# Graph network on one Trainium2 core: the message layers reduce the products of four columns in one VectorE instruction

## The chip, the cores and the metric

The kernel runs on one core of a Trainium2 chip. The metric is device time in microseconds (us) of one execution; less is better.

## The reference, cut to what matters

A graph with 3125 nodes of 16 features and 103125 edges, sorted by destination, goes through four networks. The change touches only the second (`_L1_gnn_ref`), which has four layers:

```python
w = _kernel_net(edge_attr, kW1, kb1, kW2, kb2, kW3, kb3).reshape(-1, LATENT, LATENT)   # a 16x16 matrix per edge
for i in range(DEPTH):                                      # DEPTH = 4
    msg = jnp.einsum('ei,eio->eo', nodes[src], w)           # per edge: a row of 16 times its 16x16 matrix
    agg = jax.ops.segment_sum(msg, dst, num_segments=n)
    agg = agg * inv_deg
    nodes = jax.nn.gelu(agg + nodes @ root_W[i] + root_b[i])
```

Here `_kernel_net` is two gelu layers of width 128 and a linear layer `h @ kW3 + kb3` of width 256. Everything is float32.

## The kernel before, in words

**Tiling.** The edges lie as 128 partitions x 806 columns. A layer works through 31 chunks (`NCH`) of 26 columns (`CH`), that is 13 pairs of columns (`PAIRS`). `over_chunks` writes out the first two and the last three chunks and runs the others in a hardware loop of two chunks a turn. Each engine has its own queue of instructions; they meet through semaphores only.

**A chunk of a message layer** (kind `"mlp"`), by engines:

- SyncE loads the chunk's hidden activations `h2s` (computed once, kept in DRAM), the source indices and the index rows for picking, and stores the scanned rows of an earlier chunk.
- GpSimd gathers the source rows of 15 of the 26 columns from the node table with indirect DMAs (L735). The rows of the other 11 columns are picked by TensorE with one-hot matrices (L1101, a tile of 15 small matmuls per column) and put in place by VectorE in `keep` (L1639, L1646).
- ScalarE puts the bias of the edge matrices into the PSUM bank of each pair (L914, `bias_out`) for pairs 2 to 12. Between these copies it makes the one-hot matrices for a chunk two ahead (L836 and L843) and copies the last chunk's scanned rows out (L906).
- TensorE adds `h2 @ kW3` into that bank (L1150, four matmul instructions a column pair), two pairs, then two pick tiles, then two pairs and so on. For pairs 0 and 1 it writes the bias itself (L1137).
- VectorE multiplies the bank, 128 x 512 values (2 columns x 16 outputs x 16 inputs), by the gathered rows (L1727) into a buffer `prod`, and sums over the 16 inputs (L1734) into `scan_in`. After the 13 pairs come `keep` for the next chunk, the scan over equal destinations (L1769), the carry (L1771), one one-hot matrix (`make_last_hot`, L1589) and the scan flags of the next chunk (L1712).

**What sets the order around the change.** There are four PSUM banks for the pairs (`W_RING = 4`, `ring`, `ago`). A bank is free again when the product that read it is done: for pairs 4 and up, ScalarE's bias copy for pair i waits for the product of pair i - 4 (`prod_done`), TensorE's matmuls wait for that copy (`bias_in`), VectorE's product waits for the matmuls (`w_ready`). The reduction frees only the `prod` buffer (`reduced`), of which there are three, used in turn. VectorE's order is written out: the product of pair i, then the reduction of pair i - 1.

Of the kernel before, what the change touches and what calls it, by code (L numbers as in the profile page):

```python
# [18 lines left out]
ALU = mybir.AluOpType  # L19
ACT = mybir.ActivationFunctionType  # L20
AX_X = mybir.AxisListType.X

P = 128
# [5 lines left out]
CH = 26  # L29
NCH = COLS // CH  # L30
HALF = NCH // 2
PAIRS = CH // 2
REL = 8
KD = 128
DEPTH = 4
# [11 lines left out]
CC = 256  # L47
# [43 lines left out]
OWN_BIAS = (0, 1)  # L91
ACT_BIAS = [i for i in range(PAIRS) if i not in OWN_BIAS]
W_BANKS = (0, 1, 4, 5)
# [3 lines left out]
def ring(size, s, i):  # L97

    while i < 0:
        i, s = i + PAIRS, 1 - s  # L100
    return (i + s * (PAIRS % size)) % size

# [13 lines left out]
def half(k):  # L116

    return k // 2
# [15 lines left out]
def build(nc, x, src, srcT, dst, ends, etype, eaT, efT, W1, b1, W2, b2, Wfc, bfc, kW1, kb1, kW2, kb2, kW3, kb3,  # L134
          rootW, rootb, RW1, Rroot1, Rb1, RW2, Rroot2, Rb2, Wm, bm, Wa, ba, out, upto=9):
    with ExitStack() as ctx:
# [11 lines left out]
        table32 = dram("table32", [N, 32])  # L148
        rel32 = dram("rel32", [N * REL, 32])
        rel16 = dram("rel16", [N * REL, 16])  # L150
        sums16 = dram("sums16", [P * COLS + 1, 16])
# [6 lines left out]
        rel_index = dram("rel_index", [P, COLS], I32)  # L158
        rel_hot = dram("rel_hot", [P, NCH * RP * REL], BF16)
        ea_parts = dram("ea_parts", [K9, COLS * P], BF16)  # L160
# [44 lines left out]
        def carve(parts, *shape, dt=F32):  # L205
            n = 1
            for d in shape:
                n *= d
            full = n
            if dt in (BF16, F16):  # L210
                n = (n + 1) // 2
            v = arena[0:parts, at[0]:at[0] + n]
            at[0] += n
            assert at[0] <= limit[0], at[0]
            if dt != F32:
                v = v.bitcast(dt)
                v = v[:, 0:full]
            if len(shape) == 2:
                v = v.rearrange("p (a b) -> p a b", a=shape[0])
            if len(shape) == 3:  # L220
                v = v.rearrange("p (a b c) -> p a b c", a=shape[0], b=shape[1])
            return v
# [17 lines left out]
        kept = [carve(P, 480) for _ in range(2)]  # L240
        feat = carve(NP, NT, 48)
        shared = at[0]
        prod = [carve(P, 2, CC) for _ in range(3)]
        agg = carve(P, NT, 32)
        tmp = carve(NP, NT, 48)
        turned_at = at[0]
# [4 lines left out]
        at[0] = turned_at  # L251
        by_rel = [carve(P, RP, REL * 16) for _ in range(2)]
        assert at[0] <= off_at
# [206 lines left out]
        def groups_before(st):  # L460
            return NCH * sum(PICK.get(STAGES[i][0], (0, 0))[1] for i in range(st))
# [26 lines left out]
        def _(sp):  # L488
# [45 lines left out]
            for st, (name, C, kind) in enumerate(STAGES[:upto]):  # L534
# [64 lines left out]
                def body(k, s):  # L599
# [11 lines left out]
                    if st == 0 and (not known(k) or k >= 2):  # L611

                        sp.wait_ge(h1_ready, k * PAIRS - PAIRS)
                    if kind == "mlp":

                        if not known(k) or k >= 2:
                            sp.wait_ge(w_ready, k * PAIRS + (NCH * PAIRS * (st - 2) - PAIRS))
                        elif st > 2:
                            sp.wait_ge(w_ready, NCH * PAIRS * (st - 2))
                        elif k == 0:  # L620
# [727 lines left out]
        def _(dve):  # L1348
            v = nc.vector
# [251 lines left out]
            def edge_sums(st, C, kind):  # L1601
# [5 lines left out]
                sin3, sfl3, sout3 = (a.rearrange("p (c u) -> p c u", u=CH + 1) for a in (sin, sfl, sout))  # L1607
                q0 = NCH * PAIRS * (st - 2)
# [96 lines left out]
                def body(k, s):  # L1705
                    r = rows[s].rearrange("p a b -> p (a b)")[:, 0:CH * C].rearrange("p (u c) -> p u c", c=C)
                    o = scanned_rows[s].rearrange("p a b -> p (a b)")[:, 0:CH * C].rearrange("p (u c) -> p u c", c=C)
                    flags = notstart[:, :].rearrange("p (k u) -> p k u", u=CH)[:, k, :]

                    if not isinstance(k, int) or k0 + k >= 1:  # L1710
                        dve.wait_ge(scanned, k + k0)
                    v.tensor_scalar(sfl3[:, :, 1:CH + 1], flags.unsqueeze(1).broadcast_to([P, C, CH]), 1.0, None,  # L1712
                                    ALU.mult).then_inc(flags_made, 1)
                    if kind == "mlp":
                        dve.wait_ge(gathered[s], half(k) * (16 * D) + (gb[s] + 16 * D))
                        if m:

                            dve.wait_ge(kept_rows, k * groups + (groups_before(st) + groups))
                        for i in range(PAIRS + 1):
                            if i < PAIRS:  # L1720
                                q = k * PAIRS + i

                                dve.wait_ge(w_ready, q + (q0 + 1))

                                if i >= 3:
                                    dve.wait_ge(reduced, q + (q0 - 2))
                                v.tensor_tensor(prod[i % 3].rearrange("p t (o i) -> p t o i", o=16),  # L1727
                                                ps[:, W_BANKS[ring(W_RING, s, i)], :].rearrange("p (t o i) -> p t o i", t=2, o=16),
                                                r[:, 2 * i:2 * i + 2, :].unsqueeze(2).broadcast_to([P, 2, 16, 16]),
                                                ALU.mult).then_inc(prod_done, 1)  # L1730
                            if i:
                                q = k * PAIRS + i - 1
                                dve.wait_ge(prod_done, q + (q0 + 1))
                                v.tensor_reduce(sin3[:, :, 2 * i - 1:2 * i + 1].rearrange("p o t -> p t o"),  # L1734
                                                prod[(i - 1) % 3].rearrange("p t (o i) -> p t o i", o=16), AX_X, ALU.add)\
                                    .then_inc(reduced, 1)

                        if not known(k) or k + 1 < NCH:
                            keep(k + 1, 1 - s)
                        dve.wait_ge(reduced, k * PAIRS + (q0 + PAIRS))  # L1740
                    else:
                        dve.wait_ge(gathered[s], half(k) * (16 * D) + (gb[s] + 16 * D))
                        if m and kind == "plain":

                            dve.wait_ge(kept_rows, k * groups + (groups_before(st) + groups))
                        to = sin3[:, :, 1:CH + 1].rearrange("p c u -> p u c")
                        if kind == "weighted":
                            w = weight[:, :].rearrange("p (k u) -> p k u", u=CH)[:, k, :]
                            if CP == 32:
                                sift(k, s)  # L1750
                                dve.wait_ge(edge_sifted, k * 3 + 3)
                                v.tensor_tensor(to, r, w.unsqueeze(2).broadcast_to([P, CH, C]), ALU.mult).then_inc(rows_taken, 1)
                            else:
                                v.tensor_tensor(to[:, 0:D, :], r[:, 0:D, :], w[:, 0:D].unsqueeze(2).broadcast_to([P, D, C]), ALU.mult)\
                                    .then_inc(rows_taken, 1)

                                dve.wait_ge(edge_made, k * 4 + 4)
                                v.tensor_tensor(to[:, D:CH, :], ps[:, 6 + s, 0:m * C].rearrange("p (u c) -> p u c", c=C),
                                                w[:, D:CH].unsqueeze(2).broadcast_to([P, m, C]), ALU.mult).then_inc(edges_taken, 1)
                                dve.wait_ge(edges_taken, k + 1)  # L1760
                        else:
                            v.tensor_copy(to, r).then_inc(rows_taken, 1)
                        dve.wait_ge(rows_taken, k + (NCH * taken + 1))
                    dve.wait_ge(flags_made, k + (k0 + 1))
                    dve.wait_ge(carried, k + (k0 + st + 1))

                    if not isinstance(k, int) or k0 + k >= 1:
                        dve.wait_ge(rows_scanned, k + k0)
                    v.tensor_tensor_scan(sout, sfl, sin, 0.0, ALU.mult, ALU.add).then_inc(scanned, 1)  # L1769
                    dve.wait_ge(scanned, k + (k0 + 1))  # L1770
                    v.tensor_copy(sin3[:, :, 0:1], sout3[:, :, CH:CH + 1]).then_inc(carried, 1)  # L1771
                    if kind == "mlp":
                        return

                    sb0 = 16 * ((HALF + 1) if s == 0 else HALF) * st
                    if not isinstance(k, int) or k >= 2 or st:
                        dve.wait_ge(stored[s], half(k) * 16 + sb0)
                    v.tensor_copy(o, sout3[:, :, 1:CH + 1].rearrange("p c u -> p u c")).then_inc(rows_scanned, 1)
# [52 lines left out]
            for d in range(DEPTH):  # L1831
                st = 2 + d
# [237 lines left out]
```

## Time and profile before

| | |
|---|---|
| median of 3 runs | 7766.22 us (7764.2 to 7766.62) |
| profiled execution, its own time | 7763.14 us |
| its span in the profile | 7761.3 us |
| mean granted TensorE clock | 0.89 of full speed |
| busy: TensorE, VectorE, GpSimd, ScalarE | 6323.3, 6123.4, 5364.6, 2987.7 us |

The span is from the first to the last instruction that the profiler recorded in one execution; the run's time holds a little more. Busy time of an engine leaves out its waits. A line such as L1727 is a line of the kernel as printed above. In rows that give idle time, the name behind the arrow is what the engine waited for. The four message layers run from about 1440 to 4200 us of the span.

### The profile page before, as it was taken

To read this page: it belongs to the slowest core of one execution; us is meant where nothing else is said; L and a number is where in the kernel's file an instruction comes from. 1 tells how busy PE (TensorE), PEld (TensorE's weight loads), DVE (VectorE), ACT (ScalarE), POOL (GpSimd) and SP (SyncE) were. 2 spreads that over 40 slices of the span, in tenths; PEclk is the share of its full clock that TensorE was granted. 3 is DMA by queue.
4 is the path that set the end of the run, shared out by engine and by line. 5 is a ranking of instruction groups with operands and counts; after the bars stand their busy time and mean duration, and the time that the engine had idled before them with its cause. 6 is when DMAs were issued, how large, how long until landed. Compare 5 with 4: busy or idle time off the path is not lost.

```text
span 7761.3 us, 159575 instructions
## 1 busy us (share of the span) xinstructions
PE 6323.3 (81%) x57231; PEld 4630.8 (60%) x57231; DVE 6123.4 (79%) x10291; ACT 2987.7 (38%) x4196; POOL 5364.6 (69%) x5031
## 2 busy tenths in 40 slices
PE   0999799799799979988997888667768888888883
PEld 0666799677677767776776877666633333333331
DVE  8444588699799969996997666455569999999998
ACT  1565000688688868877884000000001111111112
POOL 1777577667577757767774777677767777777773
PEclk9999799799899989998998666677779999899996
DMA  4554222333333323333333222211124444444444
GB/s 148 144 157 154 47 69 67 87 115 119 91 106 121 112 82 121 112 100 103 114 114 88 54 50 54 40 31 29 27 74 165 165 174 174 173 167 165 165 166 162
DMA packets 357647, 854.91 MB, mean 110 GB/s; under 512 B 170693, under 2 KB 273067, under 8 KB 320487
## 3 DMA queue, kind: packets, MB, share of 16 engines
q1 hardware_dynamic: 201463, 737.15, 26.6%
q0 software_dynamic: 151552, 62.66, 6.8%
q10 hardware_dynamic: 4464, 52.82, 1.6%
q8 instruction: 109, 1.79, 0.1%
q14 instruction: 59, 0.48, 0.0%
HBM read 396.10 MB, written 456.18 MB: 110 GB/s over the span
## 4 chain that ended last, share of the span: by engine, by line
DVE 30%; issue 26%; POOL 20%; PE 15%; ACT 6%; DMA 2%; DVEq 1%; SPq 0%; ACTq 0%; POOLq 0%
POOL arena L735 17%; PE ps L1101 8%; DVE arena L1898 5%; DVE arena L1932 5%; PE ps L1150 4%; DVE arena L1727 3%; ACT ps L914 3%; DVE arena L1946 3%; DVE arena L1734 3%; POOL arena L748 2%; ACT arena L836 2%; DVE arena L1923 2%; DVE arena L1639 2%; DVE arena L1769 2%; PE ps L1048 1%
## 5 line engine op out<-in xcount | busy, mean ns | idle before, releaser
L735 POOL DMA_INDIRECT arena<-table,index x2635 | 2581.2, 980 | 941.5 <-issue 750.5
L1101 PE MATMUL ps<-arena 128*128 128x80 bf16 (+1 forms) x42780 | 2225.8, 216 | 118.1 <-DVE arena L1582 81.0
L1101 PEld LDWEIGHTS ps<-arena 128*128 128x128 bf16 x42780 | 2139.2, 103 | 289.0 <-issue 94.7
L1150 PE MATMUL ps<-kW3s,arena 128*128 128x256 f32 x6448 | 1669.3, 395 | 150.5 <-ACT ps L914 145.5
L771 POOL DMA_INDIRECT arena<-table,index x806 | 1424.3, 1767 | 273.6 <-issue 239.0
L1150 PEld LDWEIGHTS ps<-kW3s,arena 128*128 128x128 f32 x6448 | 1140.9, 190 | 416.2 <-ACT ps L914 264.7
L735 POOL DMA_INDIRECT arena<-rel,index x961 | 1012.3, 1053 | 351.0 <-issue 279.8
L1727 DVE TENSOR_TENSOR arena<-ps,arena 128x512 f32<-128x512 f32 x1612 | 1084.5, 679 | 86.9 <-PE ps L1150 86.9
L1301 PE MATMUL ps<-arena 128*128 128x512 f32 x1612 | 856.2, 689 | 323.9 <-DVE arena L1887 281.2
L1734 DVE TENSOR_REDUCE arena<-arena 128x32 f32<-128x512 f32 x1612 | 1077.5, 675 | 0.0
L836 ACT ACTIVATE arena<-arena,neg_lanes 128x1408 bf16<-128x1408 f16 x496 | 722.7, 1459 | 649.0 <-DMA arena<-pick_index 535.2
L914 ACT ACTIVATE ps<-bias_rows 128x512 f32<-128x512 f32 x1364 | 789.4, 584 | 397.5 <-DVE arena L1727 369.6
L986 ACT ACTIVATE arena<-ps 128x256 f32<-128x256 f32 x434 | 245.9, 566 | 1685.3 <-PE ps L1315 1685.3
L1301 PEld LDWEIGHTS ps<-arena 128*128 128x128 f32 x1612 | 348.4, 222 | 821.0 <-issue 424.7
L843 ACT ACTIVATE arena<-arena 128x1408 bf16<-128x1408 bf16 x496 | 674.4, 1361 | 0.0
L1639 DVE TENSOR_TENSOR arena<-ps,pick_mask 128x480 f32<-128x480 f32 (+1 forms) x620 | 377.4, 635 | 360.5 <-PE ps L1101 342.9
L1887 DVE TENSOR_TENSOR arena<-ps,arena 128x512 f32<-128x512 f32 x806 | 546.1, 684 | 16.6 <-PE ps L1301 9.8
L1932 DVE SCALAR_TENSOR_TENSOR arena<-arena 128x512 f32<-128x512 f32 x744 | 552.3, 742 | 2.6
L1314 PE MATMUL ps<-arena,ident 128*128 128x256 f32 x868 | 448.9, 599 | 54.0 <-DVE arena L1923 16.4
L1315 PE MATMUL ps<-arena,neg_ident 128*128 128x256 f32 x868 | 418.3, 563 | 0.0
L1582 DVE TENSOR_SCALAR arena<-arena,lanes 128x1536 bf16<-128x1536 f16 (+2 forms) x620 | 364.2, 652 | 52.0 <-DMA arena<-pick_index 52.0
L1898 DVE SCALAR_TENSOR_TENSOR arena<-arena 128x256 f32<-128x256 f32 x806 | 383.8, 476 | 6.5
(309 smaller groups left out, 5695.6 us busy)
## 6 DMA issues: line engine op xcount, KB each, us to landing
arena<-h_dram SPq DMA_DIRECT2D x124, 1664.0 KB
sum_rows<-arena SPq DMA_DIRECT2D x62, 3328.0 KB, 11.2
peak_rows<-arena SPq DMA_DIRECT2D x62, 1664.0 KB, 12.9
arena<-table,index POOLq DMA_INDIRECT x3441, 5.7
h_dram<-arena ACTq DMA_DIRECT2D x31, 1664.0 KB
arena<-pick_index SPq DMA_DIRECT2D x124, 352.0 KB
sums<-arena SPq DMA_DIRECT2D x186, 208.0 KB
sums<-arena SPq DMA_DIRECT2D x62, 416.0 KB
```

The source lines that it names most:

```text
L735: nc.gpsimd.indirect_dma_start(r[:, u * C:(u + 1) * C], None, tables[st], bass.IndirectOffsetOnAxis(index[:, s, u:u + 1], 0))\
L771: nc.gpsimd.indirect_dma_start(xrows[s][:, u * 16:(u + 1) * 16], None, table16, bass.IndirectOffsetOnAxis(index3[:, s, u:u + 1], 0)).then_ ...
L836: nc.scalar.activation(far_off[near % 2][:, 0:m * P], pick_in[s][:, 0:m * P], ACT.Abs, bias=neg_lanes[:, near:near + 1]).then_inc(off_made, 1)
L843: nc.scalar.activation(hot[s][:, near - 1, 0:m * P], far_off[(near - 1) % 2][:, 0:m * P], ACT.Relu, bias=1.0, scale=-1.0).then_inc(hot_mad ...
L914: nc.scalar.activation(ps[:, W_BANKS[ring(W_RING, s, i)], :], bias_rows[:, :, :].rearrange("p a b -> p (a b)"), ACT.Copy).then_inc(bias_in, 1)
L1101: mm = nc.tensor.matmul(to, hot[s][:, near, c * P:(c + 1) * P], part[:, near, :], start=(near == 0 and q == 0), stop=(near == NEAR - 1 and ...
L1150: m = nc.tensor.matmul(ps[:, b, j * CC:(j + 1) * CC], h2s[s][:, (2 * i + j) * P:(2 * i + j + 1) * P], kW3s[:, :], start=False, stop=(j == ...
L1301: nc.tensor.matmul(ps[:, u % RING, :], efTs[s][:, u * P:(u + 1) * P], Wcat.rearrange("p a b -> p (a b)"), start=True, stop=True).then_inc( ...
L1727: v.tensor_tensor(prod[i % 3].rearrange("p t (o i) -> p t o i", o=16), ps[:, W_BANKS[ring(W_RING, s, i)], :].rearrange("p (t o i) -> p t o ...
L1734: v.tensor_reduce(sin3[:, :, 2 * i - 1:2 * i + 1].rearrange("p o t -> p t o"), prod[(i - 1) % 3].rearrange("p t (o i) -> p t o i", o=16), ...
L1898: v.scalar_tensor_tensor(out=peak[s][:, u, :], in0=before, scalar=flag3[s][:, 1, u:u + 1], in1=vals[s][:, u, 0:CC], op0=ALU.add, op1=ALU.m ...
L1932: v.scalar_tensor_tensor(out=vals[s][:, u, :], in0=vals[s][:, u - 1, :], scalar=flag3[s][:, 0, u:u + 1], in1=vals[s][:, u, :], op0=ALU.mul ...
```

## The change

The products keep their size of one pair each, but write into the halves of a buffer of four columns, and one reduction sums a whole buffer: two pairs, 128 x 1024 values. A chunk has 13 pairs, so it has six such reductions and one of a single pair (`FOURS` = 7). The buffers become two of four columns in place of three of two. The reduction that follows an even product takes the two pairs before it.

```diff
+FOURS = (PAIRS + 1) // 2
...
-        prod = [carve(P, 2, CC) for _ in range(3)]
+        prod = [carve(P, 4, CC) for _ in range(2)]
...
+                        f0 = NCH * FOURS * (st - 2)
                         for i in range(PAIRS + 1):
                             if i < PAIRS:
                                 q = k * PAIRS + i
 
                                 dve.wait_ge(w_ready, q + (q0 + 1))
 
-                                if i >= 3:
-                                    dve.wait_ge(reduced, q + (q0 - 2))
-                                v.tensor_tensor(prod[i % 3].rearrange("p t (o i) -> p t o i", o=16),
+                                j = i // 2
+                                if j >= 2 and i % 2 == 0:
+                                    dve.wait_ge(reduced, k * FOURS + (f0 + j - 1))
+                                v.tensor_tensor(prod[j % 2][:, 2 * (i % 2):2 * (i % 2) + 2, :].rearrange("p t (o i) -> p t o i", o=16),
                                                 ps[:, W_BANKS[ring(W_RING, s, i)], :].rearrange("p (t o i) -> p t o i", t=2, o=16),
                                                 r[:, 2 * i:2 * i + 2, :].unsqueeze(2).broadcast_to([P, 2, 16, 16]),
                                                 ALU.mult).then_inc(prod_done, 1)
-                            if i:
-                                q = k * PAIRS + i - 1
-                                dve.wait_ge(prod_done, q + (q0 + 1))
-                                v.tensor_reduce(sin3[:, :, 2 * i - 1:2 * i + 1].rearrange("p o t -> p t o"),
-                                                prod[(i - 1) % 3].rearrange("p t (o i) -> p t o i", o=16), AX_X, ALU.add)\
+                            if i and i % 2 == 0 or i == PAIRS:
+                                j = (i - 1) // 2
+                                n = min(4, CH - 4 * j)
+                                dve.wait_ge(prod_done, k * PAIRS + (q0 + min(2 * j + 2, PAIRS)))
+                                v.tensor_reduce(sin3[:, :, 4 * j + 1:4 * j + n + 1].rearrange("p o t -> p t o"),
+                                                prod[j % 2][:, 0:n, :].rearrange("p t (o i) -> p t o i", o=16), AX_X, ALU.add)\
                                     .then_inc(reduced, 1)
 
                         if not known(k) or k + 1 < NCH:
                             keep(k + 1, 1 - s)
-                        dve.wait_ge(reduced, k * PAIRS + (q0 + PAIRS))
+                        dve.wait_ge(reduced, k * FOURS + (f0 + FOURS))
```

## Rows read from the trace of the kernel before

**Rows 1.** The page: busy us and share by engine; costliest groups (busy, mean ns, idle before).

```profile
PE 6323.3 (81%) x57231; PEld 4630.8 (60%) x57231; DVE 6123.4 (79%) x10291; ACT 2987.7 (38%) x4196; POOL 5364.6 (69%) x5031
...
L1727 DVE TENSOR_TENSOR arena<-ps,arena 128x512 f32<-128x512 f32 x1612 | 1084.5, 679 | 86.9 <-PE ps L1150 86.9
...
L1734 DVE TENSOR_REDUCE arena<-arena 128x32 f32<-128x512 f32 x1612 | 1077.5, 675 | 0.0
```

**Rows 2.** Busy time by stage: a stretch inside the second message layer.

```profile
2207.00:2749.00 542.00, 499.71 (x5700) 406.10 (x5697) 514.96 (x885) 448.84 (x518) 384.45 (x438) 1.00 0.38 116
```

**Rows 3.** Timeline of VectorE, one chunk: start us, length us, line, operation.

```profile
2522.71 1.28 DVE L1727 TENSOR_TENSOR arena<-ps,arena 128x512 f32<-128x512 f32 x2
...
2531.65 0.68 DVE L1727 TENSOR_TENSOR arena<-ps,arena 128x512 f32<-128x512 f32 x1
...
2533.43 0.68 DVE L1734 TENSOR_REDUCE arena<-arena 128x32 f32<-128x512 f32 x1
2534.84 0.69 DVE L1727 TENSOR_TENSOR arena<-ps,arena 128x512 f32<-128x512 f32 x1 [0.72 <-PE ps L1150]
...
2543.45 1.28 DVE L1727 TENSOR_TENSOR arena<-ps,arena 128x512 f32<-128x512 f32 x2
```

**Rows 4.** The chain of waits in the same chunk: start us, us, what.

```profile
2522.71 1.30 DVE arena L1727 x2
...
2531.01 0.60 ACT ps L914
2531.65 1.13 PE ps L1150 x4
2532.78 1.07 PE ps L1101 x30
2533.86 0.95 PE ps L1150 x4
```

**Rows 5.** Timeline of ScalarE, same chunk: the bias copies of pairs 4 to 8.

```profile
2523.43 1.20 ACT L914 ACTIVATE ps<-bias_rows 128x512 f32<-128x512 f32 x2 [2.92 <-DVE arena L1727]
...
2525.93 0.58 ACT L914 ACTIVATE ps<-bias_rows 128x512 f32<-128x512 f32 x1
...
2527.71 0.58 ACT L914 ACTIVATE ps<-bias_rows 128x512 f32<-128x512 f32 x1
...
2529.13 0.59 ACT L914 ACTIVATE ps<-bias_rows 128x512 f32<-128x512 f32 x1
```

**Rows 6.** Timeline of TensorE: pair 8, pairs 10 and 11, the next chunk's first.

```profile
2530.38 1.10 PE L1150 MATMUL ps<-kW3s,arena 128*128 128x256 f32 x4
...
2533.69 1.97 PE L1150 MATMUL ps<-kW3s,arena 128*128 128x256 f32 x8
...
2537.60 1.99 PE L1150 MATMUL ps<-kW3s,arena 128*128 128x256 f32 x8
```

**Rows 7.** Reductions by line and shape: busy us, mean ns of one, idle before.

```profile
L1646 DVE TENSOR_REDUCE arena<-arena 128x96 f32<-128x480 f32 x496 | 311.0, 643 | 0.0
L1646 DVE TENSOR_REDUCE arena<-arena 128x80 f32<-128x400 f32 x124 | 69.3, 559 | 0.0
L1676 DVE TENSOR_REDUCE arena<-arena 128x48 f32<-128x384 f32 x93 | 47.9, 543 | 0.0
...
L2027 DVE TENSOR_REDUCE arena<-arena 125x64 f32<-125x1024 f32 x1 | 1.9, 1858 | 0.0
```

**Rows 8.** Timelines of chunk 0 (first row) and chunk 29 of the first layer.

```profile
1455.21 0.69 DVE L1727 TENSOR_TENSOR arena<-ps,arena 128x512 f32<-128x512 f32 x1 [0.40 <-PE ps L1150]
...
2044.96 1.28 DVE L1727 TENSOR_TENSOR arena<-ps,arena 128x512 f32<-128x512 f32 x2
...
2054.99 1.97 PE L1150 MATMUL ps<-kW3s,arena 128*128 128x256 f32 x8
...
2056.28 0.68 DVE L1727 TENSOR_TENSOR arena<-ps,arena 128x512 f32<-128x512 f32 x1
```

**Rows 9.** Waits, message layers: us in total, times, the longest.

```profile
DVE arena L1727 <- PE ps L1150: 86.9, 132, 0.7
```

## The prediction

> **What bounds the kernel now.** I read the page's busy shares first. VectorE and TensorE both stand near 80% of the span [rows 1], so neither is excused by its average, and the change touches only one part of the span: the four message layers. There I read the stages' busy times. In a stretch of 542 us of the second layer VectorE is busy 514.96 us, ScalarE 448.84, TensorE 499.71, at a granted clock of 1.00 [rows 2], the upper level (2.4 GHz). VectorE is nearly full, but not quite: its products L1727 waited 86.9 us for TensorE's L1150, and its reductions L1734 never waited [rows 1]. The question is where in a chunk that wait sits, because time saved ahead of a wait only makes the wait longer.
>
> The timeline of one chunk answers it [rows 3]. I call the 13 products of a chunk T0 to T12 and the reductions R0 to R12. T0 starts at 2522.71, T10 at 2534.84 after 0.72 us of idleness, the next chunk's T0 at 2543.45. Between T0 and T9, and again from T10 on, the engine enters no other wait for TensorE. So a chunk of 20.74 us is two stretches: T0 to T10, 12.13 us, which ends in a wait, and T10 to the next T0, 8.61 us, which VectorE fills alone.
>
> What sets the first stretch is in the chain of waits [rows 4]: T0 frees a PSUM bank, ScalarE works through its queue (bias copies L914, and L836, L843 and L906 between them) up to the bias copy for pair 9 at 2531.01, TensorE multiplies pair 9 (1.13), does two pick tiles (1.07), then pair 10 (0.95), and T10 starts. VectorE has only T0 and T1 in this chain: the copies for pairs 4 and 5 waited 2.92 us for T0, but the next ones, for pairs 6, 7 and 8, have no wait entered [rows 5].
>
> I checked that against the rule of the code that the copy for pair i waits for product i-4. With T8 at 2531.65 [rows 3] and two instructions of 0.595 each per pair, T2, T3, T4, T5 start at 2524.51, 2525.70, 2526.89, 2528.08 and end 0.68 later. The copies start at 2525.93, 2527.71, 2529.13 [rows 5] and 2531.01 [rows 4]: 0.7, 1.3, 1.6 and 2.3 us after what they need. ScalarE is late by its own queue, so earlier products do not bring T10 forward.
>
> **The change part by part.** The order of the instructions is what matters. Before: T0 T1 R0 T2 R1 ... T10 R9 T11 R10 T12 R11 R12. After, with R' a reduction of two pairs (1024 elements) and r one of a single pair: T0 T1 T2 R'0 T3 T4 R'1 T5 T6 R'2 T7 T8 R'3 T9 T10 R'4 T11 T12 R'5 r.
>
> *Price of an instruction.* From T8 at 2531.65 to R8 at 2533.43 three instructions pass in 1.78 us: a pitch of 0.595 for a duration of 0.675 to 0.68 [rows 1, 3]; 0.08 of each overlaps the next.
>
> *Price of R'.* None of this walk with 1024 elements is in the trace. Reductions whose inner axis is contiguous last 559 ns for 400, 643 for 480 [rows 7] and 675 for 512 [rows 1]; (643 - 559)/80 = 1.05 ns per element, and 643 + 32 x 1.05 = 677 hits the third. So 675 + 512 x 1.05 = 1.21 us long, a pitch of 1.13. From below: 384 elements last 543 ns [rows 7], which gives 132/128 = 1.03 ns per element and a pitch of 1.12. From above: no fixed cost saved, 2 x 0.595 = 1.19; and far above, L2027, 1024 elements in 1858 ns [rows 7], a pitch of 1.78. That one walks its inner axis in steps of 16 elements, L1734 does not, and L1734's own 512 lie on the contiguous line, so I take 1.13. R' saves 0.06 us over two old reductions; six per chunk, 0.36 us.
>
> The Trainium skill (Perfetto Trace Analysis, Optimizing Scalar/DVE Operations) puts the overhead of a VectorE operation on SBUF at about 60 ns and says that larger operations raise throughput if the engine is saturated; the trace agrees in size. Taken as if VectorE were saturated all chunk long, the rule gives rival A below. The same section says that where Vector is not saturated but makes others wait, it is smaller pieces that let work finish sooner; that is the direction of my forecast.
>
> *First stretch, T0 to T10.* VectorE now has 10 products and 4 R' ahead of T10: 10 x 0.595 + 4 x 1.13 = 10.47 us, where it had 10 products and 9 reductions, 11.31. T10 cannot start before 12.13 whatever VectorE does. T8 too will wait: by arithmetic it could start at 8 x 0.595 + 3 x 1.13 = 8.15, but pair 8 starts on TensorE at 2530.38, and a product starts 1.15 after its pair's first matmul (2534.84 - 2533.69) [rows 3, 6], so 8.82. R'3 and T9 then end at about 11.2, before 12.13. The 0.84 us of VectorE time gone from this stretch turn wholly into idleness; its price is nothing.
>
> *Second stretch, T10 to the next T0.* Before, R9 to R12: 4 x 0.595 = 2.38. After, R'4, R'5 and r: 2 x 1.13 + 0.595 = 2.855. The reduction of pair 8 has slipped behind T10 (+0.595), the two fused ones give back 0.12: +0.475 us per chunk. Nothing hides it: from T10 to the keep, scan and next T0 VectorE runs back to back, and ScalarE's first bias copy that matters waits for that T0 (2.92 us idle, [rows 5]). T11 comes 0.53 later against T10; the banks of the last products go to the next chunk's first pairs, which start at 2537.60 [rows 6], 5.85 us ahead of the next T0: half a microsecond there is no stall.
>
> *The new waits.* T4, T6, ... wait for R'(j-2) with a product between them, as R' waits for a product with another behind it, the spacing of now (0.595, more than the 0.08 of overlap): nothing. Two buffers of four columns do not hold a bank longer, since a bank is freed by the product, not by the reduction.
>
> *Other chunks.* Chunk 0 of a layer waits for TensorE ahead of T10 too (0.40 idle at 1455.21) [rows 8]: +0.475. The list of waits has 132 of them, 33 a layer, the longest 0.7 us [rows 9]: one of about 0.71 at T10 in each of chunks 1 to 28 (28 x 4 x 0.71 = 79.5 of the 86.9 us), the five others in chunk 0. Chunk 29 has no wait: T0 at 2044.96, T10 at 2056.28; but pair 10 starts on TensorE at 2054.99, plus 1.15 is 2056.14 [rows 8], so T10 gains only 0.14: +0.335. In chunk 30 no pick tiles are left, VectorE alone counts: -0.36.
>
> *Sum.* 29 x 0.475 + 0.335 - 0.36 = 13.75 us per layer, 55.0 us for four. The profiled execution has a span of 7761.3 and took 7763.14; +55.0 is 7818.1. The median of the runs is 7766.22, 3.1 higher, so I state 7821. By the bounds of R': 1.12 gives 29 x 0.455 + 0.315 - 0.42 = 13.1 per layer, +52; 1.19 gives 29 x 0.595 + 0.455 = 17.7, +71.
>
> **The rivals.** *A, faster: the saving is real time.* If T10 moved forward with the products, each chunk would lose 0.36 us: 124 x 0.36 = 45, so 7721. For it: VectorE is the busiest engine of the stage. Against it: the slack of 0.7 to 2.3 us at each bias copy. It decides from the point at which T10 comes 0.475 us earlier after T0.
>
> *B, no change: the stretch to T10 shrinks by about half.* If T10 came some 0.4 to 0.5 us earlier, for instance because ScalarE's queue moves quicker with earlier products, the two effects cancel: about 7766. Against it, again, that only T0 and T1 stand in its chain, and they do not move.
>
> *C, much slower: R' runs at the strided rate of L2027.* With a pitch of 1.78, T10 is at 10 x 0.595 + 4 x 1.78 = 13.07, +0.94, and the rest grows by 2 x 1.78 + 0.595 - 2.38 = 1.775: 2.7 us per chunk, 124 x 2.7 = 337, so about 8100. Against it: the walk is the one of today's L1734.
>
> **How the numbers follow.** The forecast 0.76, within it 7800 to 7838 (upper end the price 1.19; lower end a T10 that comes 0.15 us earlier, 112 x 0.15 = 17 less). A 0.12, B 0.07, C 0.03; 0.02 for a milder gain than A. To leave out no more than 2 in 10 the range reaches over B: 7750 to 7840. A change of 0.2% (15.5 us) is about the least that a measurement of this kernel tells from none. Slower 0.79, same 0.07, faster 0.14.
>
> **What would show it.** Reductions: 744 of 1024 elements at about 1.21 us and 124 of 512. T0 to T10 still 12.1 us in steady chunks; T10 to the next T0 about 0.475 longer. Products now idle twice per chunk, at T8 about 0.6 and at T10 about 0.9, in all about 175 us in place of 86.9. VectorE's busy time falls while the span grows. The prediction is wrong if T0 to T10 shortens, or if the later T10-to-T0 stretch hides the half microsecond.

## The result, and the profile after

The changed kernel takes 7838.5 us (median of 4 runs, 7836.3 to 7839.8), the kernel before 7766.1 (4 runs, 7764.2 to 7766.6): a ratio of 1.0093, 95% interval [1.0076, 1.0111], or 72.4 us more. The forecast was 55 us more, 7821, in a range of 7750 to 7840. The span of the profiled execution is 7838.0 us, 76.7 more than before; the two profiled executions lie on opposite sides of their medians.

The page of the changed kernel, its busy shares and the two groups of the change (busy us, mean ns, idle before), which answer to [rows 1]:

```profile
PE 6340.4 (81%) x57231; PEld 4633.5 (59%) x57231; DVE 6096.4 (78%) x9547; ACT 2988.9 (38%) x4196; POOL 5417.4 (69%) x5031
...
L1730 DVE TENSOR_TENSOR arena<-ps,arena 128x512 f32<-128x512 f32 x1612 | 1049.8, 681 | 184.6 <-PE ps L1151 183.1 <-issue 1.3
L1738 DVE TENSOR_REDUCE arena<-arena 128x64 f32<-128x1024 f32 x744 | 899.0, 1208 | 0.0
...
L1738 DVE TENSOR_REDUCE arena<-arena 128x32 f32<-128x512 f32 x124 | 84.1, 678 | 0.0
```

VectorE is busy 27 us less and the kernel is slower. The reductions did what was costed: 1208 ns for 1024 elements (1.21 us was worked out). The wait of the products for TensorE rose from 86.9 to 183.1 us.

The timeline of VectorE over one chunk, the one that has the same place in the loop as that of [rows 3]:

```profile
2514.82 1.88 DVE L1730 TENSOR_TENSOR arena<-ps,arena 128x512 f32<-128x512 f32 x3
...
2523.72 0.69 DVE L1730 TENSOR_TENSOR arena<-ps,arena 128x512 f32<-128x512 f32 x1 [0.65 <-PE ps L1151]
2524.33 1.21 DVE L1738 TENSOR_REDUCE arena<-arena 128x64 f32<-128x1024 f32 x1
2525.46 0.68 DVE L1730 TENSOR_TENSOR arena<-ps,arena 128x512 f32<-128x512 f32 x1
2527.02 0.69 DVE L1730 TENSOR_TENSOR arena<-ps,arena 128x512 f32<-128x512 f32 x1 [0.88 <-PE ps L1151]
2527.63 1.21 DVE L1738 TENSOR_REDUCE arena<-arena 128x64 f32<-128x1024 f32 x1
2528.75 1.30 DVE L1730 TENSOR_TENSOR arena<-ps,arena 128x512 f32<-128x512 f32 x2
2529.97 1.81 DVE L1738 TENSOR_REDUCE arena<-arena 128x64 f32<-128x1024 f32 x2
2531.68 1.13 DVE L1640 TENSOR_TENSOR arena<-ps,pick_mask 128x480 f32<-128x480 f32 x2
...
2536.20 1.87 DVE L1730 TENSOR_TENSOR arena<-ps,arena 128x512 f32<-128x512 f32 x3
```

T0 is at 2514.82, T8 waits 0.65 us, T10 waits 0.88 and starts at 2527.02, the keep (L1640) at 2531.68, the next T0 at 2536.20. So T0 to T10 is 12.20 us (12.13 before, [rows 3]), and T10 to the next T0 9.18 (8.61 before). The engine now waits twice in the first stretch, and the reduction that slipped behind T10 makes the second one longer: of the 0.57 us, 0.49 stand between T10 and the keep (4.66 for 4.17).

The timeline of TensorE in the same chunk, pairs 8 to 12, answers to [rows 6]:

```profile
2522.49 1.10 PE L1151 MATMUL ps<-kW3s,arena 128*128 128x256 f32 x4
2523.75 1.13 PE L1151 MATMUL ps<-kW3s,arena 128*128 128x256 f32 x4 [0.15 <-ACT ps L915]
2524.72 1.24 PE L1102 MATMUL ps<-arena 128*128 128x80 bf16 x30
2525.79 1.97 PE L1151 MATMUL ps<-kW3s,arena 128*128 128x256 f32 x8
2527.59 0.70 PE L1102 MATMUL ps<-arena 128*128 128x80 bf16 x15
2528.13 1.10 PE L1151 MATMUL ps<-kW3s,arena 128*128 128x256 f32 x4
```

Pair 10 starts 10.97 us after T0 (2525.79 - 2514.82), before 10.98 (2533.69 - 2522.71, [rows 3, 6]): TensorE's side of the first stretch has not moved. But T10 starts 1.23 us after its pair (2527.02 - 2525.79), where it was 1.15, and T8, which now waits as well, also 1.23 (2523.72 - 2522.49).

### The profile page after: what moved, and what is told of

Its sections match the earlier page's. It is cut to its first block, busy times and chain, and to the rows that moved or that the text cites. A ratio compares the mean times of both kernels' runs of the same rounds, so it can differ in the third digit from the quotient of the medians.

```text
span 7838.0 us, 158315 instructions
## 1 busy us (share of the span) xinstructions
PE 6340.4 (81%) x57231; PEld 4633.5 (59%) x57231; DVE 6096.4 (78%) x9547; ACT 2988.9 (38%) x4196; POOL 5417.4 (69%) x5031
## 4 chain that ended last, share of the span: by engine, by line
DVE 27%; issue 25%; POOL 18%; PE 9%; ACT 6%; DVEq 2%; DMA 1%; ACTq 0%; POOLq 0%; SPq 0%
POOL arena L736 16%; DVE arena L1902 5%; DVE arena L1936 4%; PE ps L1151 4%; DVE arena L1730 4%; DVE arena L1950 3%; PE ps L1102 3%; ACT arena L837 2%; ACT ps L915 2%; POOL arena L749 2%; DVE arena L1738 2%; DVE arena L1927 2%; DVE arena L1773 2%; DVE arena L1640 2%; DVE arena L1647 1%
## 5 line engine op out<-in xcount | busy, mean ns | idle before, releaser
L736 POOL DMA_INDIRECT arena<-table,index x2635 | 2636.6, 1001 | 947.1 <-issue 760.9
L772 POOL DMA_INDIRECT arena<-table,index x806 | 1426.0, 1769 | 274.2 <-issue 238.4
L1730 DVE TENSOR_TENSOR arena<-ps,arena 128x512 f32<-128x512 f32 x1612 | 1049.8, 681 | 184.6 <-PE ps L1151 183.1
L1738 DVE TENSOR_REDUCE arena<-arena 128x64 f32<-128x1024 f32 x868 | 972.6, 1133 | 0.0
L1640 DVE TENSOR_TENSOR arena<-ps,pick_mask 128x480 f32<-128x480 f32 (+1 forms) x620 | 377.5, 635 | 357.0 <-PE ps L1102 340.4
L1891 DVE TENSOR_TENSOR arena<-ps,arena 128x512 f32<-128x512 f32 x806 | 547.4, 685 | 17.6 <-PE ps L1302 11.4
```

The costliest lines, as they stand in the source:

```text
L736: nc.gpsimd.indirect_dma_start(r[:, u * C:(u + 1) * C], None, tables[st], bass.IndirectOffsetOnAxis(index[:, s, u:u + 1], 0))\
L772: nc.gpsimd.indirect_dma_start(xrows[s][:, u * 16:(u + 1) * 16], None, table16, bass.IndirectOffsetOnAxis(index3[:, s, u:u + 1], 0)).then_ ...
L1730: v.tensor_tensor(prod[j % 2][:, 2 * (i % 2):2 * (i % 2) + 2, :].rearrange("p t (o i) -> p t o i", o=16), ps[:, W_BANKS[ring(W_RING, s, i) ...
L1738: v.tensor_reduce(sin3[:, :, 4 * j + 1:4 * j + n + 1].rearrange("p o t -> p t o"), prod[j % 2][:, 0:n, :].rearrange("p t (o i) -> p t o i" ...
```

## The experiments

Twelve kernels ran, all timed beside the kernel before on their own chip (its median there 7761 to 7765 us). The letters T, R and R' are those of the prediction.

**1. The moved buffers.** Is the growth of the product buffers, which shifts everything behind them in SBUF, a cost?

```diff
-        prod = [carve(P, 2, CC) for _ in range(3)]
+        prod = [carve(P, 2, CC) for _ in range(4)][:3]
```

> The kernel before, with only the space of the product buffers grown from three to four pairs (the fourth is never used), so that everything behind it in SBUF moves as it does in the change. The trace after has some 4 us more ahead of the message layers and about 2 us more at layer boundaries, where the change edits nothing. If the moved layout is the cause: 7770 to 7776 us, with the same delay of about 4 us at the start of the first message layer. If it is chance from one execution to the next: 7766 within 3 us, and the delay is gone.

Measured: 7766.2 us, ratio 1.0001 [0.9992, 1.001]. The layout costs nothing that can be measured; at the start of the message layers this run was 0.8 us earlier than the kernel before, so the 4 us of the changed kernel there were chance.

**2. The order of two waits.** T10 starts 0.08 us later after its matmuls than before.

```diff
-                                dve.wait_ge(w_ready, q + (q0 + 1))
-
                                 j = i // 2
                                 if j >= 2 and i % 2 == 0:
                                     dve.wait_ge(reduced, k * FOURS + (f0 + j - 1))
+
+                                dve.wait_ge(w_ready, q + (q0 + 1))
```

> The changed kernel, with the wait for the reduction set ahead of the wait for TensorE's matmuls. In the loop's chunks T10 comes 12.20 us after T0, in the chunks written out 12.10. Theory: the value that the wait for the reduction needs is computed from the loop's register after the wait for the matmuls has ended, 0.09 us on the path. Then T10 is back at 12.10 to 12.13 us in all chunks and the time falls by 26 x 4 x 0.09 = 9 us, to about 7829. Rival: the 0.09 us has another cause: 12.20 and 7838 stay.

Measured: 7825.0 us, ratio 1.0076 [1.0062, 1.009]; 13.5 us less than the changed kernel against 9 expected, and 59.5 more than the kernel before on its own chip (7765.4). VectorE's timeline of one chunk, T0 and T10 (T9 stands between):

```profile
2529.26 1.87 DVE L1730 TENSOR_TENSOR arena<-ps,arena 128x512 f32<-128x512 f32 x3
...
2541.37 0.69 DVE L1730 TENSOR_TENSOR arena<-ps,arena 128x512 f32<-128x512 f32 x1 [0.89 <-PE ps L1151]
...
2546.04 1.13 DVE L1640 TENSOR_TENSOR arena<-ps,pick_mask 128x480 f32<-128x480 f32 x2
```

T0 to T10 is 12.11 again, T10 to the keep 4.67, where it is 4.66 in the changed kernel and 4.17 in the kernel before. The order of the waits made the 0.09 us in the loop's chunks. That it is the arithmetic on the loop's register behind the first wait fits, since the written-out chunks never had it, but only the order was tried.

**3. The single reduction first.** Same instructions as the change, grouped 0, 1+2, 3+4, ... 11+12, with the waits in the order of experiment 2. The order of VectorE's products and reductions, not the code:

```diff
-order: T0 T1 T2 R'(0,1) T3 T4 R'(2,3) ... T9 T10 R'(8,9) T11 T12 R'(10,11) r(12)
+order: T0 T1 r(0) T2 T3 R'(1,2) ... T9 R'(7,8) T10 T11 T12 R'(9,10) R'(11,12)
```

> The same number and sizes of reductions as in the change, six of two pairs and one of one, but the single one first: pair 0, then 1 and 2, and so on to 11 and 12. After T10 stand two double reductions and no single one. Theory (only what stands behind T10 counts): the stretch from T10 to the keep is 3 products and 2 double reductions, 4.66 - 0.595 = 4.07 us against 4.17 before, so 0.1 us less per chunk than before, 12 us in all, and 1 to 2 us from the last two chunks of each layer: 7750 to 7756, or up to 7764 if the moved layout costs 8 us. Rival (a double reduction or the two shared buffers cost time in themselves): 7830 or more, as the change.

Measured: 7877.2 us, ratio 1.0142 [1.0127, 1.0158]. My expectation had the sign wrong. VectorE's timeline behind T10:

```profile
2536.58 0.69 DVE L1728 TENSOR_TENSOR arena<-ps,arena 128x512 f32<-128x512 f32 x1 [0.20 <-PE ps L1151]
2537.44 0.69 DVE L1728 TENSOR_TENSOR arena<-ps,arena 128x512 f32<-128x512 f32 x1 [0.17 <-PE ps L1151]
2538.92 0.69 DVE L1728 TENSOR_TENSOR arena<-ps,arena 128x512 f32<-128x512 f32 x1 [0.79 <-PE ps L1151]
2539.53 2.34 DVE L1736 TENSOR_REDUCE arena<-arena 128x64 f32<-128x1024 f32 x2
2541.78 1.13 DVE L1640 TENSOR_TENSOR arena<-ps,pick_mask 128x480 f32<-128x480 f32 x2
```

T10, T11 and T12 have nothing between them, so T12 runs into TensorE: pair 12 starts 2.34 us after pair 10 (2528.13 - 2525.79 above), and T12 is 2.34 behind T10 here too. Both double reductions then come after it: T10 to the keep is 5.20 us, 1.03 more than before, and 1.03 x 112 chunks (those with an index of 1 to 28 in the four layers) is 115 us against 112 measured. The mechanism is the same as in the change, a reduction moved behind a product that has to wait, only more of it. Before, T12 started 2.39 us after T10: single reductions fitted that gap almost exactly.

**4. Double reductions only ahead of T10.** Pairs 0 to 7 fused, 8 to 12 one by one as before. There are three kernels of it, because the first total was puzzling. In words, not the code:

```diff
-reductions of the change:      (0,1) (2,3) (4,5) (6,7) (8,9) (10,11) (12)
+reductions of this experiment: (0,1) (2,3) (4,5) (6,7) (8) (9) (10) (11) (12)
```

> Double reductions only ahead of T10 (pairs 0 to 7, four of them), pairs 8 to 12 reduced one by one in the order of the kernel before, in four half buffers. Theory: what is saved ahead of T10 turns into idleness; T0 to T10 stays at 12.1 us and T10 to the next T0 as before: 7766 less about 2 us from the last two chunks of each layer, or up to 7773 with the layout's 8 us. Rival: VectorE's time ahead of T10 is worth its 4 x 0.06 us in each of 124 chunks, 30 us: 7736.

Measured: 7858.8 us, ratio 1.0118 [1.0102, 1.0133]. In the message layers the theory held:

```profile
2526.83 1.88 DVE L1731 TENSOR_TENSOR arena<-ps,arena 128x512 f32<-128x512 f32 x3
...
2538.94 0.69 DVE L1731 TENSOR_TENSOR arena<-ps,arena 128x512 f32<-128x512 f32 x1 [0.29 <-PE ps L1151]
...
2543.12 1.13 DVE L1640 TENSOR_TENSOR arena<-ps,pick_mask 128x480 f32<-128x480 f32 x2
...
2547.55 1.87 DVE L1731 TENSOR_TENSOR arena<-ps,arena 128x512 f32<-128x512 f32 x3
```

T0 to T10, T10 to the keep, the keep to the next T0 are 12.11, 4.18 and 4.43 us. The layers' ends, by their last scans, were 5.4 us later than in the kernel before, of which 4.6 arose at layer boundaries. The other 94 us came in the last network, whose code is the same. The waits of VectorE there (us in total, times, longest) show it; the kernel before, this kernel, then the two that followed:

```profile
DVE arena L1887 <- issue: 5.9, 17, 0.4
```

```profile
DVE arena L1891 <- issue: 99.4, 17, 5.9
```

```diff
+            for _ in range(40):        # 199 in the last build
+                step(v.memset(stat3[:, :], 0.0))
             scores_and_peaks(0, 0)
```

> The kernel with double reductions only ahead of T10 once more, with 40 memsets of one element ahead of VectorE's last stage, so that the code of that stage's loop lies elsewhere in memory. Its first run was 93 us slower, but by its trace the message layers cost 0 us more than before in each layer (5 us at their end in all) and 94 us came in the last stage, whose code is the same: 17 idle times of about 5.9 us on VectorE at the turns of its loop, where the other kernels show one. Theory: those idle times depend on where the loop's code lies. If they go: about 7766 + 40 x 0.1 = 7770, the message layers again at 0. If they stay at 17: 7860, and only the layers' own times can be read.

Measured: 7940.1 us, ratio 1.023 [1.0216, 1.0244], another 81 us more. Neither of my two cases: two idle times a turn in place of one.

```profile
DVE arena L1891 <- issue: 184.1, 34, 5.9
```

> The kernel with double reductions only ahead of T10 a third time, now with 199 memsets of one element ahead of VectorE's last stage. VectorE's program has 4031 instructions in the kernel before and 3731 in the change, 3787 with early double reductions only and 3828 with 40 memsets more; the last stage's loop had about no idle time at its turns in the first two, one of 5.9 us a turn in the third, two in the fourth. The memsets took 0.11 us each. 
Measured: 7784.1 us, ratio 1.0023 [1.0014, 1.0032]. The idle times are back to what the kernel before has:

```profile
DVE arena L1891 <- issue: 6.1, 17, 0.4
```

Less the 22 us of the 199 memsets, that is 7762, against 7765.2 for the kernel before on that chip: four double reductions ahead of T10, 496 in the whole kernel at 0.06 us each, would be 30 us if they counted, and are worth about 3 (the 22 us are an estimate, 199 x 0.11, so 3 is hardly told from nothing).

**5. Making the first stretch shorter.** ScalarE's copy of the scanned rows moves to where ScalarE waits for T0 anyway, and one-hot operations move behind a later bias copy. First on the kernel before:

```diff
                     for n, i in enumerate(ACT_BIAS):
-                        bias_out(k, s, i)
-                        if n == 5 and (not known(k) or k >= 1):
+                        if n == 2 and (not known(k) or k >= 1):
                             rows_out(k - 1, 1 - s)
-                        elif n % 3 != 2:
+                        bias_out(k, s, i)
+                        if n in (0, 1, 3, 5, 6, 7, 10):
                             next(ahead, None)
```

> The kernel before, with ScalarE's queue rearranged only: the copy of the scanned rows (L906, 0.9 us) moves from behind the bias copy of pair 7 to ahead of that of pair 4, where ScalarE waits for T0 anyway, and two of the one-hot operations move behind a later bias copy. Theory (T0 to T10 is set by ScalarE's queue and then TensorE's): pair 10 starts on TensorE about 0.7 us sooner, T0 to T10 goes from 12.13 to about 11.44 us, where VectorE itself needs 11.41; 28 x 4 x 0.69 = 77 us less: 7689. Rival (the stretch is set by TensorE alone): less than 0.2 us a chunk, 7745 or more.

Measured: 7662.7 us, ratio 0.9872 [0.9857, 0.9887]: 98.6 us less than the kernel before on the same chip (7761.3), more than the 77 expected. T0 to T10 is 11.30 us (T0 at 2506.48, T10 at 2517.78) and no product waits in steady chunks. I had counted with 0.69 us a chunk, and T10 comes 0.83 earlier (12.13 - 11.30): 112 x 0.83 = 93 us. So the first stretch was set by ScalarE's queue and not by TensorE alone, for which 7745 or more was expected:

```profile
2506.48 1.27 DVE L1727 TENSOR_TENSOR arena<-ps,arena 128x512 f32<-128x512 f32 x2
...
2517.78 0.67 DVE L1727 TENSOR_TENSOR arena<-ps,arena 128x512 f32<-128x512 f32 x1
```

On the fused kernel (with the waits of experiment 2):

> The same rearrangement of ScalarE's queue on the changed kernel with the order of waits of the second experiment. Theory: T0 to T10 is again 11.44 us, now by TensorE's row of pairs and pick tiles, not by VectorE (which would be there at 10.5); behind T10 the fused order still has 0.49 us more: 29 x 4 x 0.49 = 57 us above the rearranged kernel before, about 7746. Rival (the fused order loses only because of ScalarE): no slower than the rearranged kernel before.

Measured: 7709.4 us, ratio 0.9936 [0.9922, 0.9949]: 46.8 us slower than its partner, where 57 was expected. T0 to T10 is 11.20 us with a wait of 0.50 left (T0 at 2523.48, T10 at 2534.68), T10 to the keep 4.67. In sum 15.87 us against 15.47 (11.30 + 4.17): 0.40 x 112 = 45 us.

**6. TensorE's pick tiles placed later.** Two of them go behind pair 12, and fewer stand ahead of pairs 8 and 10.

```diff
+                            first_tile = {2: 0, 4: 2, 6: 5, 8: 7, 10: 8, 12: 8}
                             if i0:
-                                for go in tiles[i0 - 2:i0]:
+                                for go in tiles[first_tile[i0]:first_tile.get(i0 + 2, 9)]:
                                     go()
...
+                        for go in tiles[9:]:
+                            go()
```

> The first kernel of this set, with TensorE's 11 pick tiles placed differently: 2, 3, 2, 1, 0 and 1 ahead of the six later pairs of pairs in place of 2, 2, 2, 2, 2 and 1, and the last 2 after pair 12. Theory: VectorE is the limit of a whole chunk already, so nothing comes of it: within 5 us of that kernel, about 7687.

Measured: 7663.4 us, ratio 0.9874 [0.9859, 0.989]: nothing, as expected.

> The same placement of tiles with the fused reductions. Theory: now no product waits for its bank, VectorE is the limit of the whole chunk, and the six double reductions save their 0.06 us each: 0.36 us a chunk, 29 x 4 x 0.36 = 42 us less than the same kernel with single reductions, about 7645; the sign of the change is turned round. GpSimd's gathers need 19.4 us a chunk, VectorE then about 19.6: if GpSimd becomes the limit, the gain is 20 to 40 us. Rival (the fused reduction or its buffers cost time of their own): no faster than its partner with single reductions, 7687 or more.

Measured: 7678.7 us, ratio 0.9893 [0.9878, 0.9909]: 15 us slower than its partner, not 42 faster. One wait was left, and that is why:

```profile
2533.85 1.88 DVE L1733 TENSOR_TENSOR arena<-ps,arena 128x512 f32<-128x512 f32 x3
...
2544.83 0.69 DVE L1733 TENSOR_TENSOR arena<-ps,arena 128x512 f32<-128x512 f32 x1 [0.42 <-PE ps L1151]
```

T10 at 10.98 us after T0, where VectorE alone needs 10.48; TensorE in turn waited for ScalarE's bias copy of pair 10. So one more one-hot operation goes behind that copy:

```diff
-                        if n in (0, 1, 3, 5, 6, 7, 10):
+                        if n in (0, 1, 3, 5, 6, 10):
```

> The fused kernel with late tiles, which came out 15 us slower than its partner with single reductions, not 42 faster, because T10 still waited 0.42 us in each chunk: ScalarE's bias copy for pair 10 stood behind a one-hot operation of 1.27 us (T0 to T10 10.98 us where VectorE needs 10.48). Here that operation moves behind the copy. Theory: T0 to T10 is 10.48, T10 to the keep 4.67, together 15.15 where single reductions need 15.5: 0.35 us x 112 chunks = 39 us less than the partner: 7624. GpSimd's gathers took 20.2 us a chunk in the last run with nearly no idle time between them: if they are the limit, 7650 or more, and VectorE waits for gathered rows. Rival (a fused reduction costs time of its own): 7663 or more with no wait of VectorE to show for it.

> The partner with single reductions and the same queue of ScalarE. VectorE was already the limit of the chunk: 7663 within 5 us.

Measured: 7628.3 us fused, ratio 0.983 [0.9816, 0.9843]; 7668.8 us with single reductions, ratio 0.9878 [0.986, 0.9896]. The change is now worth 40.5 us where 39 was expected. VectorE's timeline of the fused kernel, one chunk without a wait:

```profile
2529.98 1.87 DVE L1733 TENSOR_TENSOR arena<-ps,arena 128x512 f32<-128x512 f32 x3
...
2538.74 1.21 DVE L1741 TENSOR_REDUCE arena<-arena 128x64 f32<-128x1024 f32 x1
2539.86 1.27 DVE L1733 TENSOR_TENSOR arena<-ps,arena 128x512 f32<-128x512 f32 x2
2541.06 1.21 DVE L1741 TENSOR_REDUCE arena<-arena 128x64 f32<-128x1024 f32 x1
2542.18 1.27 DVE L1733 TENSOR_TENSOR arena<-ps,arena 128x512 f32<-128x512 f32 x2
2543.38 1.80 DVE L1741 TENSOR_REDUCE arena<-arena 128x64 f32<-128x1024 f32 x2
2545.10 1.12 DVE L1643 TENSOR_TENSOR arena<-ps,pick_mask 128x480 f32<-128x480 f32 x2
```

T10 is the second of the pair at 2539.86, at 2540.46: 10.48 us after T0. The waits of all four layers, this kernel (us in total, times, longest):

```profile
DVE arena L1733 <- PE ps L1151: 9.5, 11, 1.4
```

GpSimd did not become the limit: 7650 or more was expected of that. The chunks of all kernels side by side, in us, from timelines:

| kernel | T0 to T10 | T10 to the keep | sum | whole kernel |
|---|---|---|---|---|
| before | 12.13 | 4.17 | 16.30 | 7766 |
| the change | 12.20 | 4.66 | 16.86 | 7839 |
| change, order of waits | 12.11 | 4.67 | 16.78 | 7825 |
| single reduction first | 12.11 | 5.20 | 17.31 | 7877 |
| doubles ahead of T10 only | 12.11 | 4.18 | 16.29 | 7762 (7784 less the memsets) |
| ScalarE rearranged, before | 11.30 | 4.17 | 15.47 | 7663 |
| ScalarE rearranged, fused | 11.20 | 4.67 | 15.87 | 7709 |
| and tiles late, fused | 10.98 | 4.67 | 15.65 | 7679 |
| nothing waits, fused | 10.48 | 4.64 | 15.12 | 7628 |
| nothing waits, before | 11.32 | 4.16 | 15.48 | 7669 |

## Why the prediction was right in direction and short in size

**The frame held.** A chunk is two stretches. The first ends when ScalarE and TensorE deliver pair 10, and what VectorE saves in it becomes idleness: experiment 4 shows it with nothing else changed in the second stretch. The second is VectorE's alone. Idle time was forecast as about 175 us and is 183.

**The second stretch.** +0.475 us was worked out, +0.49 is measured up to the keep. Over 29 chunks and four layers that is 57 of the 72 us.

**The price of the double reduction.** 1.21 us worked out, 1.208 measured. The far row of 1.86 us had no part in it, and rival C fell.

**The step that failed: "the new waits: nothing".** I looked at whether the data would be there and not at what a second wait costs behind the first. Setting the reduction's wait behind that for the matmuls cost 0.09 us at T10 in each of the 26 chunks in the loop, 9 us in all; turning the order round gave back 13.5 and left the change at 59.5 us, where 55 was forecast. This order is the largest part of the missing 17 us. Why a wait in that place costs 0.09 us is not shown.

**What else is missing.** VectorE's last one-hot operation (L1589, after the change L1590) went from 669 to 711 ns on average, 122 x 0.042 = 5 us, in the same second stretch. The scan flags behind it (L1712, L1713) give back about half: 393 ns before and 370 after in the 104 chunks of the loop, 2.4 us. The one-hot operation ranged from 608 to 711 ns over the kernels of this study without any edit to it; why was not tried. The rest, some 4 us, is about what single executions differ by.

**What I did not see but nearly mattered.** "Nothing hides it" was true by a hair: T12 has a bound of its own, 2.34 us behind T10, set by TensorE. The kernel before reached T12 at 2.39, the change at 2.33 to 2.34. I learned of it only from experiment 3, where I forecast a gain and got 112 us of loss.

**The rivals.** A, the saving as real time, is false for this kernel and true once nothing waits: 40.5 us of the 45 of its sum. The Trainium skill (Perfetto Trace Analysis, Optimizing Scalar/DVE Operations) says that grouping raises throughput if the engine is saturated, and its condition is what these runs turn on: the kernels of "nothing waits" agree with it, at 0.36 us per chunk (15.48 - 15.12), and the change itself, 72 us slower, goes the way of its other sentence, that breaking up instructions may let work finish sooner where the engine is not saturated but makes others wait (ScalarE waits 2.92 us for T0 [rows 5]). B did not happen: T0 to T10 never shrank by itself, in any kernel in which ScalarE's queue was left alone.

## What to carry to other kernels

Where an engine runs back to back but for one short wait per round, and others set the end of that wait, look first for what happened here: time saved ahead of the wait was worth nothing, and work that a larger instruction moved behind it cost its full length. So count what stands on each side before counting fixed costs. Remove the wait first (here by moving one copy of another engine into that engine's own idle time: 1.3%), then fuse (another 0.5%). And compare chunk by chunk, not only totals: an edit can shift the code of a later loop and cost more there than it moves where it was made.

## What the runs showed that I had not expected

**A loop's place in the program can cost 1% or more.** The loop of the last network is the same in all kernels. With 3787 instructions in VectorE's program it had one idle time of 5.85 us in each of its 17 turns (99.4 us in all), with 3828 two (184.1 us in 34), with 4031, 3731 and 3987 none but 0.35 us a turn. In the traces, one turn of each of the two slow kernels:

```profile
6537.66 1.29 DVE L1891 TENSOR_TENSOR arena<-ps,arena 128x512 f32<-128x512 f32 x2 [5.85 <-issue]
```

```profile
6561.68 0.69 DVE L1891 TENSOR_TENSOR arena<-ps,arena 128x512 f32<-128x512 f32 x1 [5.85 <-issue]
6567.11 0.69 DVE L1891 TENSOR_TENSOR arena<-ps,arena 128x512 f32<-128x512 f32 x1 [4.73 <-issue]
```

The kernel with 3987 was chosen so that its count leaves the same remainder on division by 256 as that of the change (147), and the idle times went. One such hit supports that period and does not prove it. The other counts fit it: the remainder is 191 in the kernel before, also without the idle times, 203 where there is one a turn and 244 where there are two.

The pages of the profile show what is fetched. The DMA queue for instructions in the kernel before and in the one with 3987 (the same line in both), then in the two slow kernels (the same line in both); the columns are packets, MB, share of the 16 engines:

```profile
q14 instruction: 59, 0.48, 0.0%
```

```profile
q14 instruction: 142, 1.16, 0.0%
```

The 83 packets more are about five for each of the 17 turns, so in the slow kernels instructions are fetched in the loop's turns, and in the others hardly any; the line does not name the engine that they are for. The Trainium skill (Advanced Engine Details and Errata, ISA Cache) gives an instruction cache of 32 KB in lines of 256 instructions, and the runs agree with it as far as they go. That VectorE waits for these fetches in its idle times is the likely reading and not shown: the rows say "issue" there, and the queue's packets are the same in number for one idle time a turn and for two.

**The best kernel of the study** is 1.7% faster than the kernel before: 7628.3 us, ratio 0.983 [0.9816, 0.9843]. Most of it comes from ScalarE's queue, an engine that was 38% busy over the span of the kernel before.
